# Gates from token 0 by a side path, the last layer norm by blocks inside attention, and a written-out end

### What does this kernel compute?

```python
def _gates(cls_tok, Wr):
    logits = cls_tok @ Wr.T
    top_vals, top_idx = jax.lax.top_k(logits, K)            
    masked = neg_inf.at[rows, top_idx].set(top_vals)
    return jax.nn.softmax(masked, axis=-1)
...
gates = _gates(x[:, 0, :], Wr)
mid = jnp.einsum('blh,erh->belr', x, A)
expert_out = jnp.einsum('belr,ehr->belh', mid, Bw)
weighted = jnp.einsum('be,belh->blh', gates, expert_out)
return x + weighted
...
x = x + _L0_attn_a_ref(_layernorm(x, axis=-1), ...)           # linear attention, convolution, feed-forward w1, w2, w3
x = x + _L0_ffn_ref(_layernorm(x, axis=-1), Wr, A, Bw)        # experts
x = x + _L0_attn_b_ref(_layernorm(x, axis=-1), ...)           # softmax attention, relative keys and values
x = x + _L0_ffn_ref(_layernorm(x, axis=-1), Wr, A, Bw)        # experts again
```

### Which lines change?

- Middle: three narrow products make the feed-forward result of token 0 alone; a norm of four columns, the logits and the gates follow from it between the pieces of the full product. The layer norm of all tokens comes after, with the expert products between its variances.
- Attention: the last layer norm is made for a block of 128 tokens, once the block is final, inside the loop (13 of 16 blocks; two more at once and the last one after it). The normed block goes into a free part of `XN`, one sequence further on. GpSimd adds it to X block by block.
- End: the five draining turns of the loop, the second gates, the maps and the last norms are written out in one order, and the last sequence is stored in two pieces.

`AHEAD` is 13, `span(k)` gives block k in X and its place in XN.

```diff
+            def block_residual(k, count=1):
+                x, xn = span(k, count)
+                pool.wait_ge(S["b_xn"], min(k + 1, AHEAD + 2))
+                pool.tensor_tensor(x, x, xn, ALU.add).then_inc(S["b_pre"], 1)
...
-            residual(2, "xn", 2 * NB)
+                if n % 4 == 2 and n >= 14:
+                    block_residual(n // 4 - 3)
+            block_residual(AHEAD, 2)
+            block_residual(BLOCKS - 1)
...
+            def down(b, c):
+                at, m = INTER_CHUNKS[c]
+                mm = pe.matmul(bank(0, b), w("w3")[0:m, c * D:(c + 1) * D], HID[0:m, b, c, :], start=(c == 0), stop=(c == 2))
+                if c == 2:
+                    mm.then_inc(S["w3_mm"], 1)
+            pe.wait_ge(S["hid"], NB * 2 + 1)
+            down(0, 0)
+            pe.wait_ge(S["hid"], NB * 3)
+            for c, (at, m) in enumerate(INTER_CHUNKS):
+                mm = pe.matmul(ps[:, 4, 0:NB], w("w3")[0:m, c * D:(c + 1) * D], HID[0:m, :, c, 0], start=(c == 0), stop=(c == 2))
+            mm.then_inc(S["t_w3"], 1)
+            down(0, 1)
+            pe.wait_ge(S["t_x"], 1)
+            pe.matmul(ps[:, 5, 0:NB], centre[:, :], xt[:, :], start=True, stop=True).then_inc(S["t_mean"], 1)
+            down(0, 2)
+            pe.wait_ge(S["t_sq"], 1)
+            pe.matmul(ps[:, 6, 0:NB], averager[:, :], st[:, :], start=True, stop=True).then_inc(S["t_var"], 1)
+            down(1, 0)
+            down(1, 1)
+            pe.wait_ge(S["t_xn"], 1)
+            pe.matmul(ps[0:NB, 4, 0:NE], xt[:, :], w("Wr"), start=True, stop=True).then_inc(S["lg_mm"], 1)
+            down(1, 2)
+            for c in range(3):
+                down(2, c)
+            down(3, 0)
+            down(3, 1)
+            pe.wait_ge(S["rows"], 1)
+            for c in range(NER):
+                m = pe.matmul(ps[:, 5, NB * c:NB * c + NB], gate_rows[:, 2 * c:2 * c + 2, :].rearrange("p e r -> p (e r)"),
+                              ident[0:NB, 0:NB], start=True, stop=True)
+            m.then_inc(S["g_mm"], 1)
+            down(3, 2)
+            pe.wait_ge(S["cols"], 1)
             for b in range(NB):
-                pe.wait_ge(S["hid"], NB * 2 + b + 1)
-                for c, (at, m) in enumerate(INTER_CHUNKS):
-                    mm = pe.matmul(bank(0, b), w("w3")[0:m, c * D:(c + 1) * D], HID[0:m, b, c, :], start=(c == 0), stop=(c == 2))
-                mm.then_inc(S["w3_mm"], 1)
-            layer_norm(1, 1)
+                pe.wait_ge(S["x2"], b + 1)
+                pe.matmul(bank(1, b), centre[:, :], X[:, b, :], start=True, stop=True).then_inc(S["mean"], 1)
...
+            def expert_product(b):
+                pe.wait_ge(S["gated"], b + 1)
+                for c in range(NER):
+                    m = pe.matmul(ps[:, b, 0:D], w("A")[:, c * D:(c + 1) * D], gated_B[:, b, c * D:(c + 1) * D],
+                                  start=(c == 0), stop=(c == NER - 1))
+                m.then_inc(S["map_mm"], 1)
+            def deviation_square(b):
+                pe.wait_ge(S["sq"], NB + b + 1)
+                pe.wait_ge(S["map"], b + 1)
+                pe.matmul(bank(0, b), averager[:, :], SQ[:, b, :], start=True, stop=True).then_inc(S["var"], 1)
+            expert_product(0)
+            expert_product(1)
+            deviation_square(0)
+            expert_product(2)
+            deviation_square(1)
+            expert_product(3)
+            deviation_square(2)
+            deviation_square(3)
...
-            experts(0, 1, lambda b: mean(0) if b == 1 else mean(1) if b == 3 else None)
+            for b in range(NB):
+                pe.wait_ge(S["xn"], b + 1)
+                pe.matmul(bank(1, b), expert_map[:, b, :], XN[:, b, :], start=True, stop=True).then_inc(S["y_mm"], 1)
+                if b % 2:
+                    mean(b // 2)
...
+                if r == 0 and k > 1:
+                    pe.wait_ge(S["b_ln"], min(k - 1, AHEAD))
...
+            def block_mean(k):
+                pe.wait_ge(S["xo"], k + 2)
+                pe.matmul(ps[:, 6, BLOCK:2 * BLOCK], centre[:, :], span(k)[0], start=True, stop=True).then_inc(S["b_mean"], 1)
+            def block_variance(k):
+                pe.wait_ge(S["b_dev"], k + 1)
+                pe.wait_ge(S["b_sq"], k + 1)
+                pe.matmul(ps[:, 6, 2 * BLOCK:3 * BLOCK], averager[:, :], sqb[:, :], start=True, stop=True).then_inc(S["b_var"], 1)
+            def gate_map(j):
+                pe.wait_ge(S["gated"], NB + j + 1)
+                if j > 1:
+                    pe.wait_ge(S["map"], NB + j - 1)
+                for c in range(NER):
+                    m = pe.matmul(ps[:, 2 + j % 2, 0:D], w("A")[:, c * D:(c + 1) * D], gated_B[:, j, c * D:(c + 1) * D],
+                                  start=(c == 0), stop=(c == NER - 1))
+                m.then_inc(S["map_mm"], 1)
+            def apply_map(j, to, columns):
+                pe.wait_ge(S["map"], NB + j + 1)
+                pe.matmul(ps[:, to, columns], expert_map[:, j, :], XN[:, j, columns], start=True, stop=True).then_inc(S["y_mm"], 1)
...
+                if phase == 1 and n > 12:
+                    block_variance(n // 4 - 3)
...
+                if phase == 0 and n >= 12:
+                    block_mean(n // 4 - 3)
...
-            layer_norm(3, 0)
-            experts(1, 1)
+            last = BLOCKS - 1
+            pe.wait_ge(S["b_xn"], AHEAD)
+            pe.wait_ge(S["prob"], NROW * (STEPS - 1) + 2)
+            pe.matmul(ps[0:NB, 0, 0:NE], XN[:, :, 0], w("Wr"), start=True, stop=True).then_inc(S["lg_mm"], 1)
+            relative_values(4 * last)
+            relative_values(4 * last + 1)
+            turn(STEPS, 0)
+            turn(STEPS, 1)
+            output(last - 1)
+            turn(STEPS, 2)
+            turn(STEPS, 3)
+            pe.wait_ge(S["xo"], last)
+            pe.matmul(ps[:, 4, 0:2 * BLOCK], centre[:, :], span(AHEAD, 2)[0], start=True, stop=True).then_inc(S["b_mean"], 1)
+            relative_values(4 * last + 2)
+            relative_values(4 * last + 3)
+            pe.wait_ge(S["b_dev"], AHEAD + 1)
+            pe.wait_ge(S["b_sq"], AHEAD + 1)
+            pe.matmul(ps[:, 5, 0:2 * BLOCK], averager[:, :], QB[:, 0:2 * BLOCK], start=True, stop=True).then_inc(S["b_var"], 1)
+            pe.wait_ge(S["rows"], 2)
+            for c in range(NER):
+                m = pe.matmul(ps[:, 1, NB * c:NB * c + NB], gate_rows[:, 2 * c:2 * c + 2, :].rearrange("p e r -> p (e r)"),
+                              ident[0:NB, 0:NB], start=True, stop=True)
+            m.then_inc(S["g_mm"], 1)
+            for r in range(NROW):
+                values(last, r)
+            gather(last)
+            pe.wait_ge(S["pt_act"], 2 * STEPS)
+            pe.wait_ge(S["pt_dve"], 2 * STEPS)
+            gate_map(0)
+            output(last)
+            gate_map(1)
+            pe.wait_ge(S["xo"], BLOCKS)
+            pe.wait_ge(S["b_dev"], AHEAD + 1)
+            pe.matmul(ps[:, 4, 0:BLOCK], centre[:, :], span(last)[0], start=True, stop=True).then_inc(S["b_mean"], 1)
+            gate_map(2)
+            pe.wait_ge(S["b_dev"], AHEAD + 2)
+            pe.wait_ge(S["b_sq"], AHEAD + 2)
+            pe.wait_ge(S["b_ln"], AHEAD + 1)
+            pe.matmul(ps[:, 5, 0:BLOCK], averager[:, :], QB[:, 0:BLOCK], start=True, stop=True).then_inc(S["b_var"], 1)
+            gate_map(3)
+            apply_map(1, 0, slice(0, SEQ))
+            apply_map(2, 1, slice(0, SEQ))
+            apply_map(3, 4, slice(0, SEQ))
+            pe.wait_ge(S["b_xn"], AHEAD + 1)
+            apply_map(0, 6, slice(0, SEQ - BLOCK))
+            pe.wait_ge(S["b_xn"], AHEAD + 2)
+            apply_map(0, 5, slice(SEQ - BLOCK, SEQ))
...
+            act.wait_ge(S["t_mean"], 1)
+            act.activation(st[:, :], ps[:, 5, 0:NB], ACT.Square).then_inc(S["t_sq"], 1)
+            act.wait_ge(S["t_var"], 1)
+            act.activation(rt[:, :], ps[:, 6, 0:NB], ACT.Ln, bias=ln_eps[:, 0:1]).then_inc(S["t_ln"], 1)
+            act.wait_ge(S["t_ln"], 1)
+            act.activation(rt[:, :], rt[:, :], ACT.Exp, scale=-0.5).then_inc(S["t_rt"], 1)
...
+            def block_deviation(k):
+                act.wait_ge(S["b_mean"], k + 1)
+                act.activation(span(k)[1], ps[:, 6, BLOCK:2 * BLOCK], ACT.Copy).then_inc(S["b_dev"], 1)
+                act.activation(sqb[:, :], ps[:, 6, BLOCK:2 * BLOCK], ACT.Square).then_inc(S["b_sq"], 1)
+            def block_root(k):
+                act.wait_ge(S["b_var"], k + 1)
+                act.wait_ge(S["b_xn"], k) if k else None
+                act.activation(rtb[:, :], ps[:, 6, 2 * BLOCK:3 * BLOCK], ACT.Ln, bias=ln_eps[:, 0:1]).then_inc(S["b_ln"], 1)
+                act.wait_ge(S["b_ln"], k + 1)
+                act.activation(rtb[:, :], rtb[:, :], ACT.Exp, scale=-0.5).then_inc(S["b_rt"], 1)
...
+                if n % 4 == 1 and n > 12:
+                    block_root(n // 4 - 3)
...
+                if n % 4 == 0 and n >= 12:
+                    block_deviation(n // 4 - 3)
+            sums(BLOCKS - 2)
```

(170 more changed lines are left out.)

43 lines of the change are left out of this document (23 added, 20 removed).

### What does the profiler show before the change?

One profiled execution on the slowest core, in us unless ns is written; L12 is line 12 of the kernel. 1 busy time (PEld: TensorE's weight loads), 2 busy tenths in 40 slices (PEclk: granted clock), 3 DMA queues, 4 the chain that ended last, 5 costly groups with the idle time before them and its releaser, 6 DMA issues.

```text
span 656.8 us, 22716 instructions
## 1 busy us (share of the span) xinstructions
PE 597.2 (91%) x9988; PEld 367.0 (56%) x9988; DVE 432.3 (66%) x996; ACT 352.7 (54%) x802; POOL 330.0 (50%) x344
## 2 busy tenths in 40 slices
PE   5897899498799999999999999999999999999746
PEld 2343344254556665766666576665667766565614
DVE  0797443457786766778676667877666787666243
ACT  4947642332656565565655466565555665556040
POOL 7000040306767676566767666577765665556030
PEclk9898999789999999999999999999999999999897
DMA  6060000000010110001011000111100000000001
GB/s 186 2 193 1 0 0 1 0 0 1 1 35 18 40 46 19 2 4 34 22 46 37 19 3 3 35 34 35 34 19 4 2 4 3 3 3 1 4 0 64
DMA packets 6209, 15.80 MB, mean 24 GB/s; under 512 B 1002, under 2 KB 1064, under 8 KB 5856
## 3 DMA queue, kind: packets, MB, share of 16 engines
q1 hardware_dynamic: 5664, 14.18, 7.1%
q0 software_dynamic: 448, 0.17, 0.4%
HBM read 12.48 MB, written 1.90 MB: 22 GB/s over the span
## 4 chain that ended last, share of the span: by engine, by line
PE 82%; DVE 10%; ACT 4%; issue 2%; DMA 1%; SPq 0%; DVEq 0%
PE ps L542 18%; PE ps L527 13%; PE ps L495 10%; PE ps L583 9%; PE ps L566 7%; PE ps L599 2%; PE ps L592 2%; PE ps L370 2%; PE ps L385 2%; PE ps L402 2%; PE ps L445 2%; PE ps L373 2%; PE ps L450 2%; PE ps L446 2%; DVE neg_max L1017 1%
## 5 line engine op out<-in xcount | busy, mean ns | idle before, releaser
L352 POOL TENSOR_TENSOR PROB<-PROB,inv_sum 128x512 f32<-128x512 f32 x256 | 262.3, 1041 | 157.6 <-DVE inv_sum L1021 157.6
L780 ACT ACTIVATE PROB<-ps,neg_max 128x512 f32<-128x512 f32 x256 | 174.6, 684 | 92.2 <-DVE neg_max L1017 92.1
L1017 DVE TENSOR_REDUCE neg_max<-ps 128x1 f32<-128x512 f32 x256 | 172.5, 677 | 3.6 <-PE ps L527 2.1
L1027 DVE COPY PT<-ps 128x512 f32<-128x512 f32 x128 | 88.5, 691 | 87.5 <-PE ps L542 85.7
L542 PE MATMUL ps<-ident,PROB 128*128 128x128 f32 x1024 | 140.1, 279 | 4.7 <-DVE PT L1027 1.4
L542 PEld LDWEIGHTS ps<-ident,PROB 128*128 128x128 f32 x1024 | 110.7, 141 | 57.9 <-POOL PROB L352 28.4
L787 ACT ACTIVATE PT<-ps 128x512 f32<-128x512 f32 x128 | 76.1, 594 | 97.5 <-PE ps L542 96.5
L527 PE MATMUL ps<-RK,QR 64*32 64x512 f32 (+11 forms) x2048 | 96.5, 485 | 0.0
L323 POOL TENSOR_TENSOR X<-X,XN 128x512 f32<-128x512 f32 x12 | 14.8, 1267 | 127.2 <-DVE C L822 69.9
L527 PEld LDWEIGHTS ps<-RK,QR 64*32 64x32 f32 x2048 | 31.2, 106 | 55.7 <-issue 51.9
L566 PE MATMUL ps<-PT,RV 128*32 128x64 f32 x3328 | 55.1, 223 | 4.9 <-issue 2.4
(11 more groups left out here) (177 smaller groups left out, 567.4 us busy)
## 6 DMA issues: line engine op xcount, KB each, us to landing
XN<-q_all SPq DMA_DIRECT2D x48, 128.0 KB
RV<-relv_all SPq DMA_DIRECT2D x1, 2560.0 KB, 13.2
WL<-weights_in SPq DMA_DIRECT2D x1, 1060.0 KB, 10.2
X<-x_in SPq DMA_DIRECT2D x4, 256.0 KB, 3.6
out<-X SPq DMA_DIRECT2D x4, 256.0 KB, 2.5
q_all<-QB SPq DMA_DIRECT2D x3, 256.0 KB, 2.0
W<-weights_in SPq DMA_DIRECT2D x1, 708.5 KB, 12.2
RK<-relk_all SPq DMA_DIRECT2D x2, 256.0 KB
```

The source lines that it names most:

```text
L352: pool.tensor_tensor(prob, prob, inv_sum[:, n % 2, r:r + 1].to_broadcast([P, SEQ]), ALU.mult).then_inc(S["norm"], 1)
L780: act.activation(PROB[:, n % 2, r, :], ps[:, bank_of(n, r), :], ACT.Exp, bias=neg_max[:, n % 2, r:r + 1], accum_out=row_sum[:, n % 2, r:r ...
L1017: dve.tensor_reduce(neg_max[:, n % 2, r:r + 1], ps[:, bank_of(n, r), :], AX_X, ALU.max, negate=True).then_inc(S["max"], 1)
L1027: dve.tensor_copy(PT[:, t // 2 % SLOTS, :, r, P * (t % 2):P * (t % 2 + 1)], ps[:, 2 * PAIRS[n % 3][2] + r % 2, :].rearrange("p (c q) -> p ...
```

### What were the times without the change?

| | |
|---|---|
| median of 3 runs | 658.38 us (658.12 to 660.83) |
| profiled execution, its own time | 658.56 us |
| its span | 656.8 us |
| granted TensorE clock, mean | 0.974 of full |
| TensorE (PE) busy | 597.2 us, 91% of the span |
| VectorE (DVE) busy | 432.3 us, 66% |
| ScalarE (ACT) busy | 352.7 us, 54% |
| GpSimd (POOL) busy | 330.0 us, 50% |

### What was expected?

TensorE was taken to bound the kernel, holding 82% of the chain of waits. From 658.4 us, minus 10 (middle), plus 7 (attention loop), minus 17 (end) gave 638 us, with 631 to 646 in 8 cases of 10.

### What happened to the run time?

Change in run time: -3.2%.

The changed kernel took 638.37 us (median of 4 runs, 636.07 to 641.79) beside 659.61 us for the kernel before (4 runs, 658.12 to 662.63). The ratio is 0.9677 with a 95% interval of 0.9616 to 0.9737: 3.2% faster. The profiled execution of the changed kernel was its slowest, 641.79 us with a span of 640.0 us. One experiment, the kernel with the products only, had its profiled execution at a mean granted clock of 0.559, 988.3 us long; only its three other runs are read.

The account below looks back on a forecast made before the run.

Parts of the forecast that it names:

- 21 in the forecast: End, after the last attention residual: 28.9 us of serial norm, gates, experts and maps becomes about 7.5, saving 21 us.
- The middle: Feed-forward product to first map applied: 24.9 us serial chain shortened by gates from token 0; gain about 10 us.
- instead of 1: Middle, feed-forward product: 1 us given back for side products and a wait for the hidden layer.
- the estimated 14: Middle, gap after the feed-forward product: residual and gate columns 0.9, means 3.4, expert products with variances 7, small waits.
- the cost of the block norms in the loop: Attention loop: mean and variance products, two passes each, about 0.55 us a block, 7 us loss over thirteen blocks.
- the small work on the other engines: Attention loop: block norms' small work on ScalarE, VectorE and GpSimd fits into their idle time.
- The price of a pass: Attention loop: eight such passes took 1.09 us, so a block's four take about 0.55 us.
- such waits: Loop: in-order norm waits stopping TensorE 2 us or more per block, plus gates delaying last copies: about 666 us; slower: 0.02.
- 4 us back: Last steps: VectorE's gate steps ahead of copies TensorE awaits, two blocks' norm and gate products joining: 4 us lost.
- the forecast's 11: Loop and drain together: about 7 us loss for block norms in the loop, 4 us back in the last steps.

Follow-up runs that it names:

- the kernel with the products only: Changed kernel with the thirteen in-loop block norms cut to their two TensorE products each, results unread, only the mean's wait kept: 636.98, 637.32, 637.96 us, ratio 0.9647.

### Why was the prediction right, and where it missed?

The forecast was 638 us, the time 638.4. The total agrees more closely than its terms do, and that closeness is luck.

The main cause of the gain is that the end of the kernel is no longer a serial chain. Before, 32.4 us passed from the addition of the last attention block to the end of the span; after, 10.5, a gain of 22.0 us against 21 in the forecast. Two parts make it up. The second expert stage's gates and expert maps now lie under the drain of the attention pipeline (from the last maximum of the softmax to the addition of the last block); with them alone moved back behind the last norm the kernel took 648.6 us, ratio to before 0.9818 instead of 0.968, about 9 us slower, and the end grew from 10.5 to 23.0 us. The norm of the other blocks lies inside the loop; with it moved back to the end, gates still early, the end grew from 10.5 to 18.2 us.

The middle was forecast at -10 us and measured at -9.0 from the down product of the feed-forward to the first scores (57.6 to 48.6 us); the kernel before with this new middle alone had the ratio 0.9877, 8.1 us faster. The stage of the down product grew by 2.9 us instead of 1 (10.3 to 13.2): the products of the side path and of the gates stand between its pieces for 2.2 us in the chain, the gates' product alone for 1.0, and the pieces themselves took 0.7 us more. TensorE did not wait for the gates there; their rows were written at 115.3, and their product began at 117.0. What follows, to the first application of a map, took 11.5 us instead of the estimated 14. Between the first application and the first scores 1.6 us went back (22.35 to 23.96 us): the additions to X stand behind the last of four scalings in VectorE's order, and that one now begins 2.0 us after the first application, at 132.50.

The step that was mis-sized is the cost of the block norms in the loop: two products for each of thirteen blocks on TensorE, which bounds the loop, were put at 7 us, and the small work on the other engines at nothing. Compared over four loops without block norms (443.2 to 446.4 us) and three with them (452.9 to 456.2), the norms cost 9.5 us. The price of a pass, 0.14 us, was taken from a product whose eight passes follow each other; a variance product that stands between other shapes held TensorE's queue for 0.43 us from its weight load to the next one, 0.27 by that price. There are also waits: TensorE waited 2.3 us in all for the block norm's logarithm. The forecast had named such waits as what could make the kernel slower, at 2 us or more in each of the thirteen blocks; they are real, but stand in three blocks, at 1.0 us at most. Which of the two, products or waits with the side work, costs more was not settled: with the products alone in the loop the kernel took 637.0 to 638.0 us, with no block norms 629.4 to 635.2, with all of it 637.1 to 641.9.

The other miss is the drain. The forecast took 4 us back there, because VectorE's gate steps stand ahead of copies that TensorE waits for and because a norm and the gates' product join the last steps. The gate work does cost the drain 2.6 to 4.1 us (14.7 us without it, 17.3 and 18.8 in two executions with it). But the forecast held this against the one drain of the kernel before that it had, 19.7 us, and that one was long: unchanged, in the kernel with the new middle alone, it took 16.5 us (TensorE busy for 12.9 us at a granted clock of 1.00, against 14.5 at 0.91). Two executions of the old drain average 18.1 us, two of the new one in the changed kernel 18.0: no change instead of 4 us more. The forecast also had no term for writing the drain out in one order; without the gates the written-out drain took 14.7 us beside 16.5. What of that is the new order and what is chance was not separated.

So the agreement of the total comes from a sum. In the two profiled executions of the forecast the loop came out 6 us above it (13.0 us instead of 7) and the drain 6 us below it (2.4 us less instead of 4 more). Over two executions of each, loop and drain together grew from 462.4 us (before, and with the new middle alone) to 473.7 (the changed kernel twice), 11.2 us beside the forecast's 11, but all of it in the loop (11.3 us by these four traces, 9.5 by all seven). Two steps missed in opposite directions.

The total hides one thing: the norm by blocks bought nothing that could be measured. With one norm of all tokens at the end instead, and the early gates kept by a side path of four columns, the kernel took 637.95 us, ratio 0.9665 (0.9609 to 0.9722), beside 0.9677 and 0.9685 for the changed kernel. The norm by blocks takes 7.8 us off the end and puts 9.5 into a loop in which TensorE is busy for 98% of the time; the difference is within what executions differ by.

### What carries over to other kernels?

A small decision that needs one token of each sequence can be taken from that token's columns alone, under work that has to be done anyway: here the end became 12.5 us shorter for 2.6 to 4.1 us in the drain, about 9 us in all. Before bulk work is moved from a serial end into a loop, see whether the loop's bounding engine has idle time: here it had almost none, and 7.8 us saved cost 9.5. Take the price of an added product from a place where it stands between other shapes, and compare loops over several executions before a difference of 3 us is explained.

### What did the hardware show that was not expected?

Small VectorE steps were held until a GpSimd addition ended. In the kernel before the first gate steps stand beside GpSimd's additions to X; the timeline of the middle:

```profile
121.59 4.93 POOL L323 TENSOR_TENSOR X<-X,XN 128x512 f32<-128x512 f32 x4 [31.27 <-DVE XN L817]
...
123.85 0.15 DVE L914 TENSOR_REDUCE gs<-gl 4x1 f32<-4x8 f32 x1
...
124.11 1.22 DVE L907 TENSOR_SCALAR gl<-gl,gs 4x8 f32<-4x8 f32 x1
...
125.36 1.19 DVE L908 TENSOR_TENSOR_SCAN gl<-gl 4x8 f32<-4x8 f32 x1
```

The scan ends at 126.55, near the end of the additions at 126.52; a reduction of the same tiny tile (L914) beside the same additions took 0.15 us and was not held. The same two steps in the changed kernel, where GpSimd is idle:

```profile
112.22 0.21 DVE L1104 TENSOR_SCALAR gl<-gl,gs 4x8 f32<-4x8 f32 x1
...
112.46 0.16 DVE L1105 TENSOR_TENSOR_SCAN gl<-gl 4x8 f32<-4x8 f32 x1
```

They took 0.21 and 0.16 us: the old order cost the chain 2.0 us. The Trainium skill, page "SBUF — State Buffer", section "SBUF: two separate sides", says that VectorE and GpSimd share a port pair as an exclusive lock: a VectorE instruction in a mode that uses two ports, or with two inputs in SBUF while GpSimd reads SBUF, and a GpSimd instruction block each other, the later one for the whole instruction of the first. The rows agree with it in this place: each of the two held steps took about as long as one addition (4.93 us for four), and the scan has two inputs in SBUF. No run here took the additions away by itself.

The serial gates also cost clock. Two windows over the gates of the kernel before, and one over the old gates in the kernel with the new middle alone:

```profile
635.00:640.00 5.00, 0.20 (x2) 0.10 (x2) 4.33 (x14) 0.30 (x1) 3.88 (x4) 0.72 0.00 0
637.00:648.00 11.00, 5.41 (x27) 5.32 (x28) 6.77 (x19) 0.33 (x2) 1.88 (x2) 0.53 0.00 1
```

```profile
625.00:641.00 16.00, 5.86 (x31) 5.67 (x32) 10.16 (x27) 3.30 (x8) 4.93 (x4) 0.68 0.00 1
```

After stretches in which TensorE was nearly idle (0.20 us busy in the first of these windows) it worked at the lower of its two levels, 1.2 instead of 2.4 GHz. The 32 passes of the expert products took 5.24 us there; in the changed kernel each of the four groups of eight took 1.06 to 1.16 us, and the clock of the whole end was 1.00. The gates' product took 1.86 us there and 1.05 here. An estimate from these rows puts what the clock cost on the two at 1.7 us of the 22 that the end gained. The Trainium skill, page "TensorE: Matmul & The Clock Gate", part 1, says that the clock gate is set by how busy the engine has been; the rows agree. No run here held the clock fixed to say what share of the gain is the clock's.
